# Graph attention on one core: the probability tiles turned on TensorE instead of by DMA, scores of tile 0 ahead of V

## The edit

The DMA transposes go. TensorE turns each part of a tile in two halves of eight 128x128 blocks, each block a transpose against a float16 identity, into two PSUM banks; ScalarE copies the high halves to `pT`, VectorE the low ones. The four parts of tile t + 1 stand between the four quarters of `apply` of tile t. To make room in PSUM `yps` has one bank instead of two. The x of the next head is turned by four float32 transposes, as that of head 0 already was. In head 0 the scores of tile 0 go ahead of V, and the scaled copies of adj (`bias_tile`, `bias_part`) are made earlier in ScalarE's order.

```diff
-        turn = ctx.enter_context(nc.psum_tensor("turn", [P, KC * R], f32))
-        yps = ctx.enter_context(nc.psum_tensor("yps", [P, 2, BANK], f32))
+        turn_f = ctx.enter_context(nc.psum_tensor("turn", [P, 2 * BANK], f32))
+        turn = turn_f[:, 0:KC * R]
+        turn_p = turn_f.bitcast(f16)[:, :].rearrange("p (b n) -> p b n", b=2)
+        yps = ctx.enter_context(nc.psum_tensor("yps", [P, BANK], f32))
...
-                sp.dma_start_transpose(pT[:, u, 0, :, :], p_hi).then_inc(hi_turned[u], 16)
...
-                sp.dma_start_transpose(pT[:, u, 1, :, :], p_lo[u]).then_inc(lo_turned[u], 16)
...
+            def turn_part(h, t, u, n):
+                g = T * h + t
+                if n == 0:
+                    pe.wait_ge(p_hi_ready, g + 1)
+                if n == 2:
+                    pe.wait_ge(p_split, g + 1)
+                if n < 2:
+                    pe.wait_ge(lo_out, 2 * g + n + 1)
+                else:
+                    pe.wait_ge(hi_out, 2 * g + n - 1)
+                src = p_hi if n < 2 else p_lo[u]
+                for m in range(T // 2):
+                    c0 = P * (T // 2 * (n % 2) + m)
+                    last = pe.transpose(turn_p[:, n % 2, P * m:P * m + P], src[:, c0:c0 + P], ident_h[:, :])
+                last.then_inc(p_turned, 1)
...
+            def apply(h, i, u, turning=True):
+                g = T * h + 2 * i + u
+                pe.wait_ge(hi_out, 2 * g + 2)
+                pe.wait_ge(lo_out, 2 * g + 4)
+                pe.wait_ge(y_free, g + 1)
+                for n in range(4):
+                    if turning:
+                        turn_part(h, 2 * i + u + 1, 1 - u, n)
+                    for m in range(T // 4 * n, T // 4 * n + T // 4):
+                        pe.matmul(yps[:, :], pT[:, u, 0, m, :], vw[:, m, :, :].rearrange("p s d -> p (s d)"),
+                                  start=(m == 0), stop=False)
+                        last = pe.matmul(yps[:, D:2 * D], pT[:, u, 1, m, :], vw[:, m, 0, :],
+                                         start=False, stop=(m == T - 1))
...
             project_first()
+            scores(0, 0)
             project_v(0, True)
-            scores(0, 0)
-            scores(0, 1)
-            first_head()
+            pe.wait_ge(ident_ready, 1)
+            scores(0, 1, 0)
+            head(0, False)
...
+            def take_hi(h, t, u):
+                for n in range(2):
+                    act.wait_ge(p_turned, 4 * (T * h + t) + n + 1)
+                    act.activation(pT[:, u, 0, T // 2 * n:T // 2 * n + T // 2, :].rearrange("p t n -> p (t n)"),
+                                   turn_p[:, n, :], ACT.Copy).then_inc(hi_out, 1)
...
                     t = 2 * i + u + 2
-                    bias_before(kind, t, i, u)
+                    take_hi(h, t - 1, 1 - u)
                     exp(h, t, u)
                     bias_after(kind, i, u)
                     split_p(h, t, i + 1, u)
                     raw_after(kind, i, u)
+                    bias_ahead(kind, i, u)
...
+            def take_lo(h, t, u):
+                for n in range(2):
+                    dve.wait_ge(p_turned, 4 * (T * h + t) + n + 3)
+                    dve.tensor_copy(pT[:, u, 1, T // 2 * n:T // 2 * n + T // 2, :].rearrange("p t n -> p (t n)"),
+                                    turn_p[:, n, :]).then_inc(lo_out, 1)
...
+                    take_lo(h, t + 1, 1 - u)
                     update_y(h, t, u)
```

More of the change, by code:

```diff
@@ L63, in preln_graph_attention @@
         x_nat, wo_f = rows, rows
-        x_sp_f = sb("x_sp", [P, 2 * D], f32)
-        x_sp = x_sp_f.bitcast(f16)[:, :].rearrange("p (s d) -> p s d", s=2)
-        ident = x_sp_f[:, 0:P]
+        ident = sb("ident", [P, P], f32)
+        ident_h = sb("ident_h", [P, P], f16)
         xT = sb("xT", [P, 2, 2, KC, P], f16)
@@ L135, in preln_graph_attention @@
         xT_split = sem("xT_split")
-        x_hi_ready = sem("x_hi_ready")
-        x_split = sem("x_split")
-        xT_turned = sem("xT_turned")
+        ident_ready = sem("ident_ready")
         w_squared = [sem(f"w_squared{n}") for n in "qkv"]
@@ L159, in preln_graph_attention @@
         p_split = sem("p_split")
-        hi_turned = [sem(f"hi_turned{u}") for u in range(2)]
-        lo_turned = [sem(f"lo_turned{u}") for u in range(2)]
+        p_turned = sem("p_turned")
+        hi_out = sem("hi_out")
+        lo_out = sem("lo_out")
         denom_summed = sem("denom_summed")
@@ L164, in preln_graph_attention @@
         rdenom_ready = sem("rdenom_ready")
-        turn_steps = sem("turn_steps")
         pool_steps = sem("pool_steps")
@@ L187, in score_use @@
         def score_use(h, t):
-            first = isinstance(t, int) and t == 0 and not (isinstance(h, int) and h == 0)
-            return USES * h + QK if first else USES * h + UNITS + 4 * t
+            return USES * h + QK if isinstance(t, int) and t == 0 else USES * h + UNITS + 4 * t
         def vf_use(h):
-            return QK if isinstance(h, int) and h == 0 else USES * h + VF_USE
+            return USES * h + VF_USE
         def piece(n):
@@ L204, in load_w @@
                              ).then_inc(w_loaded[n][s], 16)
[L206 to L211, removed]
-                sp.dma_start_transpose(pT[:, u, 0, :, :], p_hi).then_inc(hi_turned[u], 16)
-            def turn_lo(made, u):
-                sp.wait_ge(p_split, made)
-                sp.sem_inc(turn_steps, 1)
-                sp.dma_start_transpose(pT[:, u, 1, :, :], p_lo[u]).then_inc(lo_turned[u], 16)
[L219 to L237, removed]
             sp.dma_start(x_nat[:, :, :], x_rows[0]).then_inc(x_loaded, 16)
@@ L250, in _ @@
                 sp.dma_start(y[:, u:T:2, :], x_t[u]).then_inc(xres_loaded, 16)
[L252 to L262, removed]
+            sp.wait_ge(y_free, T * H + 1)
             sp.dma_start(out_t[T // 2 - 1, 1], y[:, T - 1, :]).then_inc(last_stored, 16)
@@ L267, in _ @@
         def _(pool):
-            pool.memset(ident, 0.0).then_inc(const_set, 1)
+            pool.memset(ident[:, :], 0.0).then_inc(const_set, 1)
             pool.memset(ref_mask[:, :], REF_MASK).then_inc(const_set, 1)
@@ L272, in _ @@
             pool.wait_ge(const_set, 4)
-            pool.affine_select(out=ident, in_=ident, compare_op=ALU.not_equal, fill=1.0, base=0,
+            pool.affine_select(out=ident[:, :], in_=ident[:, :], compare_op=ALU.not_equal, fill=1.0, base=0,
                                pattern=[[-1, P]], channel_multiplier=1).then_inc(const_set, 1)
@@ L308, in load_wo @@
             def load_wo(g):
-                pool.wait_ge(x_split, g)
+                pool.wait_ge(x_turned, g + 1)
                 pool.sem_inc(pool_steps, 1)
@@ L323, in lo_part @@
                 if not (isinstance(c, int) and c == 0):
-                    pool.wait_ge(lo_turned[u], 16 * c)
+                    pool.wait_ge(lo_out, 4 * c + 2 * u)
+                    pool.sem_inc(pool_steps, 1)
                 pool.tensor_tensor(p_lo[u], a[:, u, :], p_hi, ALU.subtract).then_inc(p_split, 1)
@@ L341, in _ @@
                 two_tiles(c)
+            two_tiles(6)
             load_wo(1)
-            two_tiles(6)
             for u in range(2):
@@ L361, in store_out @@
             def store_out(c, u):
-                pool.wait_ge(y_free, T * (H - 1) + 2 * c + u + 3)
+                pool.wait_ge(y_free, T * (H - 1) + 2 * c + u + 2)
                 pool.sem_inc(pool_steps, 1)
@@ L376, in _, with turn_x @@
         def _(pe):
-            def turn_x():
-                pe.wait_ge(x_normed, 2)
+            def turn_x(g):
+                pe.wait_ge(x_normed, 2 * g + 2)
                 for k in range(KC):
@@ L381, in turn_x @@
                         last = pe.transpose(turn[:, D * j + P * k:D * j + P * k + P], x_nat[:, j, P * k:P * k + P],
-                                            ident)
+                                            ident[:, :])
                 last.then_inc(x_turned, 1)
@@ L427, in project_first @@
                             project(use % 4, w, s, P * dc)
-                            if w == 1 and s == CP - 1 and dc == 1:
+                            if w == 1 and s == CP - 1 and dc == 0:
                                 pe.wait_ge(wscale_ready[2], 1)
@@ L461, in project_v, with scores @@
                             fold(i % 4, cp % 2, s)
-            def scores(h, t):
-                after_qk = isinstance(t, int) and t == 0 and not (isinstance(h, int) and h == 0)
+            def turn_part(h, t, u, n):
[13 more added lines that the diff above has]
+                last.then_inc(p_turned, 1)
+            def scores(h, t, turned=None):
+                after_qk = isinstance(t, int) and t == 0
                 for half in range(2):
@@ L469, in scores @@
                     for b in range(2 * half, 2 * half + 2):
+                        if turned is not None:
+                            turn_part(h, turned, turned % 2, b)
                         cols = slice(BANK * b, BANK * b + BANK)
```

(161 more changed lines are left out.)

## The computation

```python
h = jnp.maximum(_layernorm(x, axis=-1), 0.0)
q, k, v = ((h @ W).reshape(8, 2048, 256) for W in (Wq, Wk, Wv))
a = jnp.einsum('hnd,hmd->hnm', q, k) * 256 ** -0.5 + adj + adj
mask = adj == 0.0
a = jnp.where(mask, 0.0, softmax(jnp.where(mask, -1e6, a)))
out = jnp.einsum('hnm,hmd->hnd', a, v).transpose(1, 0, 2).reshape(2048, 2048)
return x + out @ Wout
```

## The kernel as it stood

| what | before |
|---|---|
| median of 3 runs | 1739.92 us |
| profiled execution, its own time | 1742.99 us |
| profiled execution, its span | 1741.2 us |
| DVE busy / ACT busy / POOL busy in the span | 1128.9 / 828.6 / 128.4 us |
| stretch 0 to 68 us (projections of head 0): PE busy, granted clock | 48.95 us, 0.97 |
| stretch 68 to 107 us (first tiles): PE busy, granted clock | 33.59 us, 0.96 |
| stretch 260 to 475 us: PE busy, granted clock | 197.69 us, 0.97 |
| stretch 690 to 905 us: PE busy, DVE busy, ACT busy, granted clock | 212.01, 130.95, 89.91 us, 1.00 |
| mean of one DVE low part, 128x2048 (L1000) | 2287 ns |
| mean of one ACT high part, 128x2048 (L625) | 1911 ns |
| mean of one ACT exponential, 128x2048 (L614) | 2093 ns |
| mean of one DVE bias and maximum, 128x1024 (L985) | 1221 ns |
| DMA transpose `pT<-p_sp`, median from issue to landing | 4.5 us |

### Its profile

One profiled execution on the slowest core, in us unless ns is written; L12 is line 12 of the kernel. 1 busy time (PEld: TensorE's weight loads), 2 busy tenths in 40 slices (PEclk: granted clock), 3 DMA queues, 4 the chain that ended last, 5 costly groups with the idle time before them and its releaser, 6 DMA issues.

```text
span 1741.2 us, 30288 instructions
## 1 busy us (share of the span) xinstructions
PE 1682.9 (97%) x10266; PEld 1005.4 (58%) x10266; DVE 1128.9 (65%) x2033; ACT 828.6 (48%) x864; POOL 128.4 (7%) x150
## 2 busy tenths in 40 slices
PE   5999999998999999999999999999999999999998
PEld 4645476444585556745576455765557555575554
DVE  5899965777556665566654766557665666655665
ACT  7787754565444444444344444344444443444432
POOL 0144420100001000010000100001000010000000
PEclk9999999999999999999999999999999999999999
DMA  7399962899927895288943889349982589917886
GB/s 254 99 261 247 235 166 80 210 250 224 196 55 181 199 216 140 57 211 199 214 109 88 204 200 225 74 109 222 208 212 68 120 224 205 211 37 165 223 212 134
DMA packets 568530, 302.30 MB, mean 174 GB/s; under 512 B 542912, under 2 KB 545600, under 8 KB 550048
## 3 DMA queue, kind: packets, MB, share of 16 engines
q1 hardware_dynamic: 546192, 147.23, 45.3%
q10 hardware_dynamic: 18144, 132.13, 21.5%
q0 software_dynamic: 4144, 22.42, 4.1%
HBM read 146.80 MB, written 18.87 MB: 95 GB/s over the span
## 4 chain that ended last, share of the span: by engine, by line
PE 75%; issue 7%; DMA 7%; DVE 5%; ACT 4%; SPq 1%; POOL 1%; DVEq 0%; ACTq 0%; POOLq 0%
PE yps L484 20%; PE yps L487 10%; PE work L475 9%; PE work L473 9%; PE work L474 9%; DMA pT<-p_sp 5%; PE work L402 5%; PE work L404 5%; PE work L403 5%; PE work L414 2%; PE work L416 2%; PE work L415 2%; DVE a L985 1%; ACT p_sp L625 1%; ACT a L614 1%
## 5 line engine op out<-in xcount | busy, mean ns | idle before, releaser
L484 PE MATMUL yps<-vw,pT 128*128 128x512 f16 x2048 | 673.0, 381 | 29.2 <-DMA pT<-p_sp 29.2
L487 PE MATMUL yps<-vw,pT 128*128 128x256 f16 x2000 | 547.6, 274 | 0.0
L614 ACT ACTIVATE a<-a,shift,kappa 128x2048 f32<-128x2048 f32 x128 | 267.9, 2093 | 584.9 <-DVE shift L993 584.8
L985 DVE CUSTOM_DVE_ANT_0 a<-work,bias 128x1024 f32<-128x1024 f32 x256 | 311.7, 1221 | 178.6 <-PE work L475 148.8
L473 PE MATMUL work<-kT,qT 128*128 128x512 f16 x1024 | 388.2, 379 | 5.8 <-DVE half_max L985 5.2
L474 PE MATMUL work<-kT,qT 128*128 128x512 f16 x1024 | 388.1, 379 | 0.0
L475 PE MATMUL work<-kT,qT 128*128 128x512 f16 x1024 | 388.1, 379 | 0.0
L484 PEld LDWEIGHTS yps<-vw,pT 128*128 128x128 f16 x2048 | 201.7, 99 | 278.2 <-issue 39.1
L1000 DVE TENSOR_TENSOR p_sp<-a,p_sp 128x2048 f16<-128x2048 f32 x112 | 256.2, 2287 | 27.3 <-ACT p_sp L625 27.3
L625 ACT ACTIVATE p_sp<-a 128x2048 f16<-128x2048 f32 x128 | 244.5, 1911 | 35.4 <-ACT mask_exp L616 17.5
L487 PEld LDWEIGHTS yps<-vw,pT 128*128 128x128 f16 x2000 | 196.5, 98 | 33.3
(11 more groups left out here) (114 smaller groups left out, 1726.1 us busy)
## 6 DMA issues: line engine op xcount, KB each, us to landing
bias<-bias_dram ACTq DMA_DIRECT2D x104, 1024.0 KB, 5.9
raw<-in_adj_dram ACTq DMA_DIRECT2D x22, 1024.0 KB, 5.4
bias_dram<-bias POOLq DMA_DIRECT2D x16, 1024.0 KB, 5.7
pT<-p_sp SPq DMA_TRANSPOSE x256, 4.5
vw<-in_L_gnn_Wq_dram SPq DMA_DIRECT2D x4, 512.0 KB, 6.6
a<-in_L_gnn_Wk_dram SPq DMA_DIRECT2D x4, 512.0 KB, 9.4
raw<-in_adj_dram SPq DMA_DIRECT2D x2, 1024.0 KB, 13.3
pT<-in_L_gnn_Wv_dram SPq DMA_DIRECT2D x4, 512.0 KB, 13.0
```

The costliest lines, as they stand in the source:

```text
L484: pe.matmul(yps[:, u, :], pT[:, u, 0, m, :], vw[:, m, :, :].rearrange("p s d -> p (s d)"), start=(m == 0), stop=False)
L487: last = pe.matmul(yps[:, u, D:2 * D], pT[:, u, 1, m, :], vw[:, m, 0, :], start=False, stop=(m == T - 1))
L614: act.activation(a[:, u, :], a[:, u, :], ACT.Exp, bias=shift[:, u:u + 1], scale=kappa[:, 0:1], accum_out=row_sum[:, u:u + 1])
L985: dve.tensor_tensor_reduce(a[:, u, cols], work[:, 2 * half:2 * half + 2, :].rearrange("p b n -> p (b n)"), bias[:, u, cols], 1.0, MASKED, ...
```

## Expected

The prediction took TensorE to bound the kernel nearly everywhere, with only about 58 us idle. It summed 1740 - 35 us won + 235 us for the blocks = 1940 us, range 1905 to 2070 us, slower at 0.96.

## Timing with the edit

The edit cost 14.1% of the run time.

The changed kernel takes 1983.93 us, the median of 4 runs (1982.09 to 1985.02), against 1738.11 us for the kernel before in the same comparison. The ratio is 1.1411 with a 95% interval of 1.1358 to 1.1465: slower by 246 us.

What follows compares the result with a forecast made beforehand.

Steps and rivals of the forecast that it cites:

- The 35 us that the change was to win: Removed DMA-transpose waits (29.2 us, mostly first two heads), earlier tile 0 scores and earlier scaled copies together win 35 us.
- TensorE bounds the kernel and a block costs by its columns: TensorE busy 1682.9 of 1741.2 us; 4096 transposes in 128 tiles, taken at 0.057 us each, add 235 us.
- Its alternative, that weight loads can't follow faster than 0.10 us: On TensorE, each block's weight load sets the pace: 410 us for all transposes; column rate mostly taken instead.
- Blocks slipping in between for nothing: TensorE blocks fit between overlapping 512-column matmuls at no cost; only waits go, about 1705 us; given little chance.
- The copies out of PSUM fit: Copies of some 2 us a tile on ScalarE and VectorE leave either busy under 10 us of some 12.

## Looking back

### Why the direction and the time were right, and the expected win was not

**The main cause.** The change moves the turning of the probabilities from the DMA queue, where it ran beside the products, to TensorE, which was busy 97% of the span already. 4096 blocks of 128x128 at 0.056 us each are 229 us of the 246 us measured. The trace shows the pace (eight blocks in 0.45 us). The run that turned one block in place of eight in most tiles, with all copies and borders kept, shows that the blocks are what costs: it took 1843.9 us, 140 us less than the changed kernel, and in a middle head 336 blocks fewer made it 18.9 us shorter, again 0.056 us each. By that pace its 2744 blocks fewer are 154 us; nearly all of the missing 14 us came back in heads 0 and 1, as idle time and a lower clock.

**TensorE bounds the kernel and a block costs by its columns: right.** The prediction put 0.057 us a block, 235 us in all, from the start-to-start times of matmuls of 512 and 256 columns; it was 0.056 us and 229 us. (Its own factors give 233 us; the rounding changes nothing.) Its alternative, that weight loads can't follow faster than 0.10 us, would have given 410 us. The eight loads of a part take 0.54 us together, so they overlap each other, and 0.10 us is how long one lasts and not how far apart two must start. The Trainium skill, page "TensorE: Matmul & The Clock Gate", section "Part 1: The HAM clock gate (the "warmup" mystery)", measures 56 ns from one 128-column matmul to the next at the full clock; this trace agrees, with 0.056 us at a granted clock of 1.00, which is the 2.4 GHz level.

**Blocks slipping in between for nothing: fell.** That would have ended near 1705 us. A matmul lasts 0.38 us and the next starts after 0.22 us, but that overlap holds no room: the products after the blocks start later by the blocks' whole time.

**The copies out of PSUM fit: right, with a size off on one engine.** The prediction had some 2 us a tile on ScalarE and on VectorE. ScalarE took 1.02 us for each of two copies, VectorE only 0.69 us. In a middle head of 238.7 us ScalarE is busy 119.9 us and VectorE 151.0 us, which is 7.5 and 9.4 us for each of its 16 tiles, under the 10 us foreseen.

**The 35 us that the change was to win: this step failed.** The prediction let the removed DMA waits (29.2 us), the earlier scores of tile 0 and the earlier scaled copies give back 35 us. Instead of that, 246 - 229 = 17 us were lost beside the blocks, and TensorE's idle time grew from 58.3 to 68.3 us. Two things took its place.

- The DMA waits went, but in head 1, which had 15.6 of their 29.2 us, two waits of 9.4 and 6.7 us came up. The copies of the turned blocks and of the turned x stand in ScalarE's order behind a scaled copy of adj, and this waited 12.5 and 6.2 us for bias stores that GpSimd issued behind longer waits of its own (59.4 and 36.3 us). The kernel before had the first of these waits of ScalarE as well, 11.5 us, but TensorE stood only some 4 us around it. With those two stores put ahead the changed kernel took 1964.7 us in place of 1983.9, 19.2 us less. Head 1 is as telling: 230.9 us before, which is 21 us more than the mean of 210.0 us of the five heads after it; 259.5 us with the change, again 20.6 us more than its later heads of 238.9 us; 240.6 us with the stores ahead.
- The earlier scores of tile 0 win nothing that was measured. Put alone into the kernel before, with the scaled copies of tiles 0 and 1 made earlier too, they gave 1746.7 us against 1742.1 us, a ratio of 1.002 (0.9993 to 1.0048): the V and fold products and the next scores then wait 9.0 us behind the softmax of tile 0 where they waited 3.3 us. What the earlier scaled copies of the later tiles are worth was not tried alone.

So the sum that the runs give is 229 us for the blocks, 19 us for the two waits behind the stores, and some -2 us for all the rest; the interval of the measured ratio leaves 9 us either way, so the rest can't be told from nothing. That it is so small, though 29.2 us of DMA waits went, fits the trace of the kernel with the two stores ahead. TensorE is idle 52.5 us there, only 5.8 us less than before the change: 12.0 us of idle time stand ahead of the turned blocks, 7.0 of them waits for a part of the softmax, and the three waits at the start are 8.3 us where they were 3.3 us. How much of the rest each takes was not measured alone in the changed kernel. The total came within 44 us of the forecast because the blocks are most of it.

The Trainium skill, page "VectorE: DVE Perf Modes", section "Rules for kernel authors", advises TensorE for a 128x128 transpose whose destination may be PSUM, and the DMA path otherwise. Here the products read the turned blocks from `pT` in SBUF, so each part had to be copied there out of PSUM; that row then points to the DMA path, and the measurement agrees, with a kernel 14% slower by TensorE. It was the blocks that cost, though, and not the copies. The time of one transpose alone would have misled: a DMA transpose of 16 blocks took 4.5 us from issue to landing, and 16 blocks on TensorE take 0.9 us. What decided is which engine had time left.

### What to carry to other kernels

Before moving work to the engine that bounds a kernel, take its idle time (span less busy) as about the most that the move can win and the start-to-start time of the moved instructions as what it costs; at 97% busy 4096 cheap blocks cost nearly all of their time. A wait that a change takes away is won only if the engine that takes over the work has no wait of its own ahead of it in its order: look at what stands before the new instruction in program order, and at whom that waits for. Where two stores and a later long wait share one queue, the stores go first.

### What the runs showed of the hardware

- A copy of 128x1024 float16 from PSUM to SBUF took 0.69 us on VectorE and 1.02 us on ScalarE, where the prediction had about 1 us for both.
- Weight loads of 0.10 us each ran eight in 0.54 us when the matmuls between them were short; their duration in a record is no pace.
- The change took the DMA share of a middle head from 0.68 to 0.20, and nothing on TensorE ran faster for it: its 512-column matmuls still start every 0.22 us.
- In head 1 the idle gaps cost more than their length: taking 16 us of waits away saved 19 us, and the granted clock of that stretch rose from 0.97 to 1.00. The trace of the changed kernel shows one place where it had been lower: TensorE stood still for 9.4 us up to 382.2 us, then was busy from 383 to 386 us at a granted clock of 0.51, the 1.2 GHz level, and from 386 to 389 us at 1.00, the 2.4 GHz level.
